# The last chunk's low part on VectorE, expert loops written out, and an earlier addition

## The edit

The low part of the last hidden chunk is made by VectorE in all tiles, not by GpSimd; the loop over pairs of experts is written out for the eight experts on every engine, so that expert numbers are constants; tile counts of four experts are packed in one word, and the sum of the counts before an expert is kept in a register. The splitting of weights is written only where an expert has a successor to split. At the end of the graph stage the last addition of `x` and `mi` stands ahead of the scatters of sequence B - 3. A table of earlier counts and its constants go. On GpSimd a wait for `zn` replaces the one for the high parts.

```diff
-        def tiles_of(engine, pair):
-            word = engine.value_load(pair_words[0:1, bass.ds(pair, 1)], min_val=1, max_val=FIELD ** 3 - 1)
...
+        def tiles_of(engine, n):
+            word = engine.value_load(words[0:1, n:n + 1], min_val=1, max_val=FIELD ** WORD - 1)
+            return [engine.snap((word // FIELD ** j % FIELD).with_bounds(min_val=1, max_val=T // TILE + 1)) for j in range(WORD)]
+        def behind(engine, base, tiles):
+            return engine.snap((base + tiles).with_bounds(min_val=1, max_val=EARLY + T // TILE + E))
...
             def second_layer(g, i, chunks=range(KH)):
-                    if c < KH - 1:
-                        pe.wait_ge(s_hl, (KH - 1) * g + c + 1)
-                    else:
-                        pe.wait_ge(s_hl3, g + 1)
+                    pe.wait_ge(s_hl, KH * g + c + 1)
...
                 pe.wait_ge(s_table, TABLE)
+                counts = [tiles for n in range(E // WORD) for tiles in tiles_of(pe, n)]
                 transpose_rows(EARLY)
-                with pe.Fori(0, E // 2) as pair:
-                    counts = tiles_of(pe, pair)
-                    for i in range(2):
...
+                base = EARLY
+                for e in range(E):
+                    pe.wait_ge(s_ewl, QUARTERS * e + QUARTERS // 2)
+                    with pe.Fori(0, counts[e]) as n:
+                        ffn(base + n, e, e % 2)
+                    base = behind(pe, base, counts[e])
...
             def hidden_parts(g, chunks):
...
-                    if c < KH - 1:
-                        if c >= HALF_H:
-                            dve.wait_ge(s_hh, (KH - HALF_H) * g + c - HALF_H + 1)
-                        dve.tensor_tensor(hl_[:, c, :], hr[:, c, :], hh[:, c, :].bitcast(F32),
-                                          ALU.subtract).then_inc(s_hl, 1)
+                        dve.wait_ge(s_hh, (KH - HALF_H) * g + c - HALF_H + 1)
+                    dve.tensor_tensor(hl_[:, c, :], hr[:, c, :], hh[:, c, :].bitcast(F32),
+                                      ALU.subtract).then_inc(s_hl, 1)
...
+            add_mi(B - 1, 1)
-            scatter_rows(B - 3, range(HALF))
+            scatter_rows(B - 3, range(1))
             scale2(B - 2)
-            scatter_rows(B - 3, range(HALF, NT))
-            add_mi(B - 1, 1)
+            scatter_rows(B - 3, range(1, NT))
...
-            with pool.Fori(0, E // 2) as pair:
...
+            for e in range(E):
...
+                with pool.Fori(0, tiles) as n:
+                    g = base + n
-                        pool.wait_ge(s_hh, (KH - HALF_H) * (g + 1))
-                        pool.tensor_tensor(hl_[:, KH - 1, :], hr[:, KH - 1, :], hh[:, KH - 1, :].bitcast(F32),
-                                           ALU.subtract).then_inc(s_hl3, 1)
+                    pool.wait_ge(s_zn, TH * (g + 1))
                     pool.wait_ge(s_rt, 16 * (g + 2))
```

More of the change, by code:

```diff
@@ L121, in moe_gnn_kernel @@
         big_i = sb("big_i", [1, 1], I32)
-        table_f = sb("table_f", [P, 2, E])
-        earlier = sb("earlier", [P, E, E])
-        tiles_earlier = sb("tiles_earlier", [P, E, E])
+        tiles_f = sb("tiles_f", [P, E])
         table_i = sb("table_i", [P, 4, E], I32)
@@ L132, in moe_gnn_kernel @@
         assert T // TILE + E < FIELD
+        WORD = 4
+        assert E % WORD == 0 and (T // TILE + 2) * FIELD ** (WORD - 1) < 1 << 24
         pair_f = sb("pair_f", [P, E // 2])
-        pair_words = sb("pair_words", [P, E // 2], I32)
+        words = sb("words", [P, E // WORD], I32)
         stage = sb("stage", [P, 2, W1N + W2N])
@@ L195, in moe_gnn_kernel @@
         s_const = sem("constants_written")
-        CONSTS = 9 + X1S
+        CONSTS = 8 + X1S
         s_adjh = sem("adjacency_high")
@@ L248, in moe_gnn_kernel @@
         TABLE = 5
-        s_base = sem("tiles_before_steps")
+        s_base = sem("tiles_in_words_steps")
         s_fill = sem("filling_stored")
@@ L259, in moe_gnn_kernel @@
         s_hr, s_hh, s_hh_act = sem("relu_chunks"), sem("hidden_high"), sem("hidden_high_by_scalar")
-        s_hl, s_hl3 = sem("hidden_low"), sem("hidden_low_of_the_last_chunk")
+        s_hl = sem("hidden_low")
         s_free = sem("ring_tiles_read")
@@ L396, in _ @@
             sp.wait_ge(s_table, TABLE)
-            with sp.Fori(0, E // 2) as pair:
-                counts = tiles_of(sp, pair)
-                for i in range(2):
[L400 to L411, removed]
+            base = EARLY
+            for e in range(E):
+                if e % WORD == 0:
+                    counts = tiles_of(sp, e // WORD)
+                tiles = counts[e % WORD]
+                sp.wait_ge(s_fill, 16 * (e + 2))
+                for parity in range(2):
+                    sp.wait_ge(s_sc[parity], 16 * NT * B // 2)
+                first_row = sp.value_load(table_i[0:1, 3, e:e + 1], min_val=0, max_val=(E - 1) * CAP + EARLY * TILE)
+                with sp.Fori(0, tiles) as n:
+                    load_tile(base + n, sp.snap((first_row + n * TILE).with_bounds(min_val=0, max_val=E * CAP - TILE)))
+                if e < E - 1:
+                    fill_behind(e + 1)
+                base = behind(sp, base, tiles)
             for n in range(2):
-                load_tile(EARLY + total + n, 0)
-            sp.wait_ge(s_rt, 16 * (EARLY + total + 3))
+                load_tile(base + n, 0)
+            sp.wait_ge(s_rt, 16 * (base + 3))
             hold(sp)
-            sp.wait_ge(s_out, 16 * TH * (EARLY + total + 1))
+            sp.wait_ge(s_out, 16 * TH * (base + 1))
             hold(sp)
@@ L615, in ffn @@
                 pe.wait_ge(s_ewl, QUARTERS * (e + 1))
-                hold(pe)
                 second_layer(g, i)
@@ L761, in hidden @@
                     act.activation(hr[:, c, :], h_ps[c], ACT.Relu,
-                                   bias=b1_t[:, bass.ds(e * KH + c, 1)]).then_inc(s_hr, 1)
+                                   bias=b1_t[:, e * KH + c:e * KH + c + 1]).then_inc(s_hr, 1)
                     if c < HALF_H:
                         act.activation(hh[:, c, :], h_ps[c], ACT.Relu,
-                                       bias=b1_t[:, bass.ds(e * KH + c, 1)]).then_inc(s_hh_act, 1)
+                                       bias=b1_t[:, e * KH + c:e * KH + c + 1]).then_inc(s_hh_act, 1)
             for k in range(QUARTERS):
@@ L781, in _ @@
             act.wait_ge(s_table, TABLE)
[L782 to L799, removed]
+            base = EARLY
+            for e in range(E):
+                if e % WORD == 0:
+                    counts = tiles_of(act, e // WORD)
+                tiles = counts[e % WORD]
+                i = e % 2
+                splits = 1 <= e < E - 1
+                with act.Fori(0, tiles) as n:
+                    g = base + n
+                    hidden(g, e)
+                    copy_transposed(g + 1)
+                    normalise(g + 2)
+                    if splits:
+                        with act.If(n < QUARTERS):
+                            split_quarter(e + 1, 1 - i, n, base)
+                            if e + 2 < E:
+                                with act.If(n < 1):
+                                    act.wait_ge(s_ewl, QUARTERS * (e + 1))
+                                    load_expert(act, e + 2, i)
+                if splits:
+                    with act.If(tiles < QUARTERS):
                         for k in range(1, QUARTERS):
                             with act.If(tiles <= k):
-                                split_quarter(e + 1, 1 - i, k, EARLY + base)
+                                split_quarter(e + 1, 1 - i, k, base)
+                base = behind(act, base, tiles)
         @block.vector
@@ L967, in hidden_parts @@
                         dve.tensor_copy(hh[:, c, :], hr[:, c, :]).then_inc(s_hh, 1)
-                    if c < KH - 1:
-                        if c >= HALF_H:
-                            dve.wait_ge(s_hh, (KH - HALF_H) * g + c - HALF_H + 1)
-                        dve.tensor_tensor(hl_[:, c, :], hr[:, c, :], hh[:, c, :].bitcast(F32),
-                                          ALU.subtract).then_inc(s_hl, 1)
-            def last_hidden_low(g):
-                dve.wait_ge(s_hh, (KH - HALF_H) * (g + 1))
-                dve.tensor_tensor(hl_[:, KH - 1, :], hr[:, KH - 1, :], hh[:, KH - 1, :].bitcast(F32),
-                                  ALU.subtract).then_inc(s_hl3, 1)
+                        dve.wait_ge(s_hh, (KH - HALF_H) * g + c - HALF_H + 1)
+                    dve.tensor_tensor(hl_[:, c, :], hr[:, c, :], hh[:, c, :].bitcast(F32),
+                                      ALU.subtract).then_inc(s_hl, 1)
             def residual(g):
@@ L1031, in make_table @@
                 dve.wait_ge(s_table, 4)
-                dve.scalar_tensor_tensor(table_f[:, 0, :], table_i[:, 2, :], 1.0, done_early[:], ALU.add, ALU.subtract).then_inc(s_base, 1)
+                dve.scalar_tensor_tensor(tiles_f[:], table_i[:, 2, :], 1.0, done_early[:], ALU.add, ALU.subtract).then_inc(s_base, 1)
```

(76 more changed lines are left out.)

## The program it belongs to

```python
x = x + gnn(layernorm(x), adj, W, b)   # deg * (mi + b) + adj @ mj, with mi, mj = x @ Wi.T, x @ Wj.T
z = layernorm(x)
idx = argmax(z @ Wg + bg)              # one expert for each token
x = x + (relu(z @ W1[idx] + b1[idx]) @ W2[idx] + b2[idx])
```

## The kernel as it stood

| | |
|---|---|
| time, median of three | 442.89 us (442.87 to 443.97) |
| time of the profiled execution | 442.65 us |
| its span | 440.8 us |
| TensorE matmul busy (PE) | 415.8 us, 94% |
| weight loads (PEld) | 401.4 us, 91% |
| VectorE (DVE) | 321.4 us, 73% |
| GpSimd (POOL) | 312.5 us, 71% |
| ScalarE (ACT) | 250.9 us, 57% |

### Profiler output for the unedited kernel

How to read it: one execution, slowest core, us unless ns; L and a number is a source line. 1 busy time by engine, 2 the same in 40 slices (tenths; PEclk the granted TensorE clock), 3 DMA queues, 4 the chain that set the end, 5 groups by cost and what they waited for, 6 DMA issues and landing times.

```text
span 440.8 us, 12121 instructions
## 1 busy us (share of the span) xinstructions
PE 415.8 (94%) x3386; PEld 401.4 (91%) x3387; DVE 321.4 (73%) x839; ACT 250.9 (57%) x607; POOL 312.5 (71%) x351
## 2 busy tenths in 40 slices
PE   9899999999999999969899899999899998999990
PEld 6699999999999999959799899999899998999990
DVE  5759888888888888887766677667567686576550
ACT  5854444444455554444667567666666755765670
POOL 6265888888888888766367667677677767667762
PEclk9999999999999999998999999999999999999997
DMA  7972444444444441244435364252252522221110
GB/s 251 347 252 98 145 145 144 145 145 146 145 145 146 145 143 51 95 151 169 144 118 187 103 217 129 80 168 96 87 172 91 177 66 102 73 79 49 46 48 4
DMA packets 40479, 57.78 MB, mean 131 GB/s; under 512 B 4734, under 2 KB 29182, under 8 KB 40448
## 3 DMA queue, kind: packets, MB, share of 16 engines
q1 hardware_dynamic: 29536, 35.22, 25.3%
q0 software_dynamic: 6624, 16.92, 10.1%
q10 hardware_dynamic: 4288, 5.25, 3.6%
HBM read 38.07 MB, written 20.62 MB: 133 GB/s over the span
## 4 chain that ended last, share of the span: by engine, by line
PE 37%; POOL 26%; issue 15%; DMA 7%; DVE 6%; POOLq 5%; SPq 1%; ACT 0%; DVEq 0%; ACTq 0%
PE ao_ps L519 12%; PE pi_ps L498 10%; PE pj_ps L498 10%; POOL res L1270 9%; POOL out L1176 7%; DMA rt<-expert_rows 5%; POOL hl_ L1265 4%; POOL tok_early L1275 3%; DVE y L993 2%; PE ao_ps L515 2%; POOL expert_rows L1219 2%; POOLq L1262 1%; DMA out<-y,tok 1%; POOLq L1270 1%; PE zt_ps L426 1%
## 5 line engine op out<-in xcount | busy, mean ns | idle before, releaser
L1176 POOL DMA_INDIRECT out<-y,tok x72 | 75.3, 1046 | 65.0 <-DVE y L993 52.8
L1219 POOL DMA_INDIRECT expert_rows<-x,slot_i x64 | 68.8, 1074 | 21.0 <-issue 16.4
L761 ACT ACTIVATE hr<-pj_ps,b_t 128x256 f32<-128x256 f32 x72 | 34.2, 475 | 74.1 <-PE pj_ps L593 72.4
L675 ACT ACTIVATE mj_h<-pj_ps,rs 128x264 fp32r<-128x264 f32 x64 | 30.7, 481 | 65.6 <-PE pj_ps L498 64.0
L971 DVE TENSOR_TENSOR hl_<-hr,hh 128x256 fp32r<-128x256 f32 x108 | 46.0, 427 | 28.2 <-ACT hh L764 25.4
L519 PE MATMUL ao_ps<-mj_h,adj_h 128*128 128x264 f32 x256 | 64.8, 284 | 0.0
L519 PE MATMUL ao_ps<-mj_l,adj_h 128*128 128x264 f32 x256 | 64.8, 284 | 0.0
L1211 POOL TENSOR_TENSOR x<-xin,mi 128x528 f32<-128x528 f32 x32 | 44.7, 1397 | 12.0 <-ACT xin L686 11.9
L519 PEld LDWEIGHTS ao_ps<-mj_l,adj_h 128*128 128x128 f32 x256 | 48.2, 188 | 0.0
L519 PEld LDWEIGHTS ao_ps<-mj_h,adj_h 128*128 128x128 f32 x256 | 48.2, 188 | 0.0
L607 PE MATMUL ao_ps<-ew_h,hh 128*128 128x256 f32 x152 | 45.5, 299 | 1.9 <-POOL hl_ L1265 1.1
(11 more groups left out here) (194 smaller groups left out, 1383.9 us busy)
## 6 DMA issues: line engine op xcount, KB each, us to landing
rt<-expert_rows SPq DMA_DIRECT2D x38, 260.0 KB
xt<-x_t SPq DMA_DIRECT2D x16, 512.0 KB, 4.7
xin<-x SPq DMA_DIRECT2D x16, 512.0 KB, 3.7
stage<-L_ffn_W ACTq DMA_DIRECT2D x10, 512.0 KB
stage<-L_ffn_W SPq DMA_DIRECT2D x6, 512.0 KB
expert_rows<-filling SPq DMA_DIRECT2D x9, 260.0 KB, 2.9
out<-y,tok POOLq DMA_INDIRECT x72
stage<-adj_t SPq DMA_DIRECT2D x2, 512.0 KB, 7.6
```

Of the source, the lines that this page charges most:

```text
L675: act.activation(mj_h[b % 2][:, t, :], pj_ps[t % 2][:, 0:GX], ACT.Identity, scale=rs1[b % 2][:, t:t + 1]).then_inc(s_mjh, 1)
L761: act.activation(hr[:, c, :], h_ps[c], ACT.Relu, bias=b1_t[:, bass.ds(e * KH + c, 1)]).then_inc(s_hr, 1)
L1176: pool.indirect_dma_start(out=out_rows, out_offset=bass.IndirectOffsetOnAxis(ap=tokens.bitcast(U32), axis=0), in_=values, in_offset=None, ...
L1219: pool.indirect_dma_start(out=rows, out_offset=bass.IndirectOffsetOnAxis(ap=slot_i[b % 2][:, t:t + 1].bitcast(U32), axis=0), in_=x1[b % X1 ...
```

## Forecast, written ahead of the run

The prediction took GpSimd to set the expert stage's pace before the change and TensorE, at about 6.08 us a tile, after it: 442.9 - 12.3 - 1.0 + 1.5 = 431.1, so 431 us, 8 in 10 between 426 and 437.

## On the chip

Slower: a run takes 3.5% more time than it did.

The kernel after took 458.95 us (median of 4 runs, 458.59 to 460.52), against 443.43 us for the kernel before, measured beside it: a ratio of 1.035 (95% interval 1.031 to 1.039), slower by 15.5 us. Its profiled execution took 458.59 us, with a span of 456.8 us against 440.8 us.

The account below looks back on a forecast made before the run.

Parts of the forecast that it names:

- GpSimd's round sets the pace of the tiles: Expert stage: GpSimd's 6.52 us a tile falls to about 5.7 without its subtraction, leaving TensorE's about 6.08 as the limit.
- 12.3: Tiles before 405 us: the forecast gain in us, 28 tiles times 0.44 us.
- a loss of 0.5: Loops and early addition together: a 1.5 us loss for written-out loops against about 1.0 us returned by the addition.
- VectorE's subtraction costs about 0.43 us: Last low part in a tile: VectorE has its input at 331.27 us and would end near 331.7, before TensorE needs it.
- Written-out loops lose 1.5 us: Expert loops: jumps back drop away but each expert starts in new code, taken as a 1.5 us loss.
- The early addition returns about 1 us: End of graph stage: of TensorE's 1.7 us wait on `x`, about 1 us returns, though scatters move back 1.4 us.
- The strongest way to a slower kernel: Each expert's new code holds engines up 1.7 us, eight times: 13.6 us in place of 1.5, giving 443.2; slower 0.06.

## Looking back

### Why the prediction was wrong

The main cause of the 15.5 us: the change took away what kept GpSimd's addition `res` behind VectorE's hidden parts. `res` now runs at the same time as a cast or subtraction of VectorE on which TensorE waits, and that one VectorE instruction takes up to 2.2 us in place of 0.43 (0.29 for a cast). This hit 31 of the 33 tiles in the expert loops. Holding `res` back until the four low parts are made, with nothing else changed, brought the changed kernel from 458.95 to 430.96 us; in the old loops over pairs of experts, with the low part on VectorE, the same wait brought 463.88 to 433.27 us.

Point by point:

- *GpSimd's round sets the pace of the tiles, and without its 0.75 us subtraction TensorE's 6.0 to 6.1 us do.* Right as far as it goes: with VectorE making the low part and `res` held back, the tiles took 6.14 us each in the old loops and 6.19 us in the written-out ones, against 6.47 us before. Those kernels took 433.27 and 430.96 us. The 431 us that were forecast were within reach, though not by the change as it was made, and that 430.96 us comes so close is in part luck: the tiles gave 10.2 us (443.47 to 433.27) in place of 12.3, and the loops and the early addition then gave 2.3 us where a loss of 0.5 was forecast.
- *VectorE's subtraction costs about 0.43 us and ends near 331.7 us, ahead of TensorE's need.* This is the step that failed. The moved subtraction itself did take 0.42 us in the tile looked at; the one ahead of it, for the third chunk, took 2.19 us. The duration was read from tiles in which GpSimd's `res` started after VectorE's hidden parts, and the change moves just that start. The prediction let GpSimd's round shrink without asking what `res` would then run beside. In the changed kernel the 144 low parts took 644 ns in the mean, with `res` held back 425 ns; TensorE's gaps ahead of the third and fourth chunk grew from 7.2 to 19.7 us over 31 tiles. With the low part alone moved and the old loops kept, the kernel took 463.88 us.
- *Written-out loops lose 1.5 us.* Small in size, and the sign isn't settled. With the low part back on GpSimd, the loops and the early addition together took the kernel from 443.47 to 439.76 us; with the low part on VectorE and `res` held, from 433.27 to 430.96 us. In both cases the tiles in the expert loops started 2.4 us earlier. The 31 tiles themselves took 1.1 us less in the first case and 1.5 us more in the second, in one profiled execution of each kernel. TensorE's jump between two pairs of experts, a gap of 1.4 us three times, fell away, and small delays at the start of a tile came instead.
- *The early addition returns about 1 us.* The wait of 1.7 us for `x` is gone and the tiles in the loops start 2.4 us sooner. No run took the addition apart from the rest of what changed ahead of that point.
- *The strongest way to a slower kernel is new code for each expert.* Not what happened: the old loops with the low part on VectorE took 463.88 us, more than the change with its 458.95.

A warning was in the trace before. These are a GpSimd addition, the VectorE instruction beside it and the copy behind it, in the timeline of the kernel before:

```profile
332.64 1.29 POOL L1270 TENSOR_TENSOR res<-rt,b_sb 128x512 f32 x1
...
332.94 1.55 DVE L953 TENSOR_TENSOR xt_lo<-stage,xt_hi  x1 [1.07 <-ACT xt_hi L693]
...
333.87 0.67 POOL L1275 COPY tok_early<-rt 128x2 int32 x1
```

The weight split of VectorE, its subtraction into `xt_lo`, took 1.55 us here. In the changed kernel, where `res` has moved away from it, the same instruction took 0.68 us. So the hold was already being paid, on an instruction for which TensorE didn't wait. It was not free: GpSimd's copy behind `res` took 0.65 to 0.68 us in the 24 tiles with a split and 0.18 to 0.20 us in the other 9, and these 0.5 us lay in GpSimd's round. The change moved the bill from the split to the low parts: the splits into `xt_lo` fell from 1153 to 685 ns in the mean as the low parts rose from 427 to 644 ns.

That it is a lock, and not a shared rate, fits the records. These are a held cast of the changed kernel, `res` and the copy behind it:

```profile
288.14 1.84 DVE L964 CAST hh<-hr 128x256 fp32r<-128x256 f32 x1
...
288.50 1.31 POOL L1253 TENSOR_TENSOR res<-rt,b_sb 128x512 f32<-128x512 f32 x1
...
289.73 0.28 POOL L1258 COPY tok_early<-rt 128x2 int32 x1
```

A held instruction ends at a fixed time behind `res`, wherever it began. The cast ends 0.17 us behind it. The low parts held in the changed kernel and in the old loops with the low part on VectorE, 41 in all, began between 0.64 us ahead of `res` and 0.41 us behind its start; 40 of them ended 0.28 to 0.30 us behind its end and one 0.38. The splits of the kernel before end 0.55 to 0.56 us behind it. So VectorE seems to stand still until shortly before `res` ends and then to take its usual time. The copy in turn waits for VectorE: it ends 0.03 to 0.05 us behind the held low part, and took about 0.40 us behind a low part and 0.66 behind a split, against 0.18 to 0.20 without either. `res` itself took 1.28 to 1.36 us in the kernels before and after. What the records don't show is why VectorE loses when it is recorded as the first to start: a low part that began 0.60 us ahead of `res` had time for its 0.42 us.

The Trainium skill states the rule, in SBUF — State Buffer, section "Who interferes with whom": a VectorE instruction with two inputs in SBUF contends with a GpSimd instruction that reads SBUF, casts can contend too, and the one that loses is blocked for the whole of the other's instruction. The trace agrees: a low part's subtraction has two SBUF inputs and took 2.19 us beside `res`, and the cast above took 1.84 us. The prediction didn't ask where `res` would fall; this rule would have been the reason to.

### What to carry to other kernels

Before an instruction is taken off GpSimd, ask where the instructions behind it will now start, and which VectorE instructions they will then overlap: an order on one engine can be what keeps two engines apart. Compare an instruction's duration in its different surroundings (here 0.68 and 1.55 us for one split) to find a hold that is already paid, and keep it, with an explicit wait, at a place where the bounding engine isn't waiting. Here such a wait turned a loss of 15.5 us into a gain of 12.5 us.

### What the runs showed of the hardware that was not expected

A wait that delays an engine made the kernel 28 us faster, since GpSimd, busy for 61% of the span, had time to spare, and TensorE was waiting for the VectorE instructions that the wait keeps clear of `res`.

In the written-out loops TensorE comes to each next tile later and later. The time from the end of the last low part to the next tile's first matmul, in the kernel after, early and late in the expert stage:

```profile
234.10 0.42 DVE L966 TENSOR_TENSOR hl_<-hr,hh 128x256 fp32r<-128x256 f32 x1
...
235.45 0.40 PE L592 MATMUL pj_ps<-zt_h,xt_hi 128*128 128x256 f32 x2
...
438.60 0.42 DVE L966 TENSOR_TENSOR hl_<-hr,hh 128x256 fp32r<-128x256 f32 x1
...
440.54 0.50 PE L592 MATMUL pj_ps<-zt_h,xt_hi 128*128 128x256 f32 x2 [0.43 <-issue]
```

It grows from 0.93 us (235.45 less 234.52) to 1.52 us (440.54 less 439.02), a little with each expert and within some of them. In the kernel before, with its loops over pairs, the tiles that waited for their last low part show 0.86 to 0.87 us all along, save at the jumps between pairs. In the changed kernel, and with the low part back on GpSimd (late starts of 5.6 us over 31 tiles), this was paid. With `res` held back the late starts come to 0.3 us; there the low parts end 1.1 to 1.8 us ahead of the next tile's first matmul, which would hide it. Its cause was not looked for and stays open.
